# Writing out TensorE's loop over batches while the other engines keep theirs

**Trace summary.** How to read it: one execution, slowest core, us unless ns; L and a number is a source line. 1 busy time by engine, 2 the same in 40 slices (tenths; PEclk the granted TensorE clock), 3 DMA queues, 4 the chain that set the end, 5 groups by cost and what they waited for, 6 DMA issues and landing times.

```text
span 418.2 us, 8927 instructions
## 1 busy us (share of the span) xinstructions
PE 394.1 (94%) x3296; PEld 342.3 (82%) x3296; DVE 284.9 (68%) x593; ACT 193.2 (46%) x386; POOL 87.0 (21%) x137
## 2 busy tenths in 40 slices
PE   3669999999999998999999999799999999999995
PEld 1368788987899887998899888798889988997894
DVE  3566878678748975279847886287855788367873
ACT  2136765644545454354446345363454544552230
POOL 5610040005300242003400053000430004000142
PEclk9959999999999999899999999899999999999999
DMA  5600010002010010100100010100101000100002
GB/s 192 200 1 2 2 53 2 2 0 54 2 53 1 6 50 3 52 2 18 37 26 26 2 53 2 53 2 2 52 2 52 2 2 0 52 2 2 0 2 100
DMA packets 8279, 12.13 MB, mean 29 GB/s; under 512 B 1050, under 2 KB 6960, under 8 KB 8240
## 3 DMA queue, kind: packets, MB, share of 16 engines
q1 hardware_dynamic: 6288, 5.94, 4.3%
q0 software_dynamic: 1536, 4.33, 3.6%
q10 hardware_dynamic: 416, 1.28, 0.9%
HBM read 7.36 MB, written 4.19 MB: 28 GB/s over the span
## 4 chain that ended last, share of the span: by engine, by line
PE 93%; DVE 2%; issue 2%; ACT 2%; DMA 1%; SPq 0%; ACTq 0%; DVEq 0%
PE ps L369 87%; PE ps L433 4%; PE ps L395 2%; ACT k_group L682 1%; DMA h<-in_ua_t 1%; DVE V L1000 1%; DVE y_lo L884 0%; ACT y_hi L682 0%; DVE h L865 0%; ACT L758 0%; DVE wqkv_lo L994 0%; PE ps L400 0%; SPq L259 0%; ACT h L682 0%; ACT round_hi L682 0%
## 5 line engine op out<-in xcount | busy, mean ns | idle before, releaser
L947 DVE TENSOR_TENSOR wts<-ps,cst 128x512 f32<-128x512 f32 x128 | 82.1, 683 | 6.8 <-PE ps L369 5.7
L369 PE MATMUL ps<-wqkv_hi,y_hi 128*128 128x352 f32 x192 | 69.2, 360 | 7.1 <-issue 4.6
L369 PE MATMUL ps<-wo_hi,at_hi 128*128 128x256 f32 x256 | 73.7, 288 | 0.0
L682 ACT ACTIVATE at_hi<-ps 128x512 fp32r<-128x512 f32 x64 | 38.3, 598 | 75.7 <-PE ps L369 75.6
L369 PE MATMUL ps<-wo_lo,at_hi 128*128 128x256 f32 x256 | 72.1, 282 | 0.0
L369 PE MATMUL ps<-wo_hi,at_lo 128*128 128x256 f32 x256 | 71.9, 281 | 0.0
L323 POOL TENSOR_TENSOR ln_ve<-ln_mv,cst 128x2 f32<-128x2 f32 (+1 forms) x33 | 6.4, 193 | 310.3 <-DVE ln_mv L877 282.8
L369 PE MATMUL ps<-wts,V 128*64 128x128 f32 x1024 | 70.0, 279 | 0.0
L369 PEld LDWEIGHTS ps<-wts,V 128*64 128x64 f32 x1024 | 54.6, 136 | 16.0 <-issue 11.3
L369 PE MATMUL ps<-wqkv_lo,y_hi 128*128 128x352 f32 x192 | 64.1, 334 | 0.0
L369 PE MATMUL ps<-wqkv_hi,y_lo 128*128 128x352 f32 x192 | 64.1, 334 | 0.0
(11 more groups left out here) (85 smaller groups left out, 619.6 us busy)
## 6 DMA issues: line engine op xcount, KB each, us to landing
out_h<-outb SPq DMA_DIRECT2D x7, 512.0 KB, 2.8
V<-in_wqkv ACTq DMA_DIRECT2D x1, 1056.0 KB, 5.3
outb<-in_wo SPq DMA_DIRECT2D x1, 1024.0 KB, 7.9
emb<-in_table,idx_cur POOLq DMA_INDIRECT x32, 2.9
raw_ff<-in_wff SPq DMA_DIRECT2D x1, 256.0 KB, 2.9
out_h<-outb SPq DMA_DIRECT2D x1, 256.0 KB, 2.1
out_h<-outb SPq DMA_DIRECT2D x2, 128.0 KB, 1.7
cst<-in_consts ACTq DMA_DIRECT2D x1, 198.5 KB, 2.5
```

The costliest lines, as they stand in the source:

```text
L369: return nc.tensor.matmul(*args, skip_group_check=True, **kw)
L682: return nc.scalar.activation(dst, src, ACT.Copy)
L947: tt(wts[:, c % 2, g * HG:(g + 1) * HG, :], ps[:, 5 + n % 2, :].rearrange("p (h t) -> p h t", t=P), causal.unsqueeze(1).to_broadcast([P, H ...
```

**Old kernel.**

- time, median of 3 (lowest, highest): 418.37 us (415.83, 418.41)
- the profiled execution, its own time: 420.03 us
- its span in the profile: 418.2 us
- mean granted TensorE clock: 0.978
- PE busy: 394.1 us, 94%
- PEld busy: 342.3 us, 82%
- DVE busy: 284.9 us, 68%
- ACT busy: 193.2 us, 46%
- POOL busy: 87.0 us, 21%
- chain that ended last, share on PE: 93%

**Computes.**

```python
def reference(x, ...):          # x: 8 batches of 512 tokens, D = 256, H = 16 heads of E = 64
    h = W[x] + 2 * (lora_B @ lora_A[:, x])                 # embedding with a low-rank addition
    y = layernorm(h)
    q, k = tanh(y @ W_Q) * (PI / 4), tanh(y @ W_K) * (PI / 4)   # one number for each head
    V = y @ W_V
    heads = cos(q) * cumsum(cos(k) * V) + sin(q) * cumsum(sin(k) * V)
    denom = cos(q) * cumsum(cos(k)) + sin(q) * cumsum(sin(k)) + 1e-6
    h = h + einsum('deh,bthe->btd', W_O, heads / denom)
    w = W_ff + up_aux @ (lora_up @ (lora_down @ down_aux))
    return h + layernorm(h) @ w.T + b
```

**Change tried.** TensorE's call of `iterations` is replaced by a Python loop that writes `run` out for each of the eight batches, with a constant batch number. The instructions that do arithmetic on the chip, their order and their operands are the same; the waits inside batches 1 to 6 are for constants, and there is no loop register and no jump back. In `run`, code that asks for a fixed batch now sees one in all eight. SyncE, GpSimd, VectorE and ScalarE keep their loops.

```diff
--- before.py
+++ after.py
@@ -663,7 +663,9 @@
                         between(b, c, 2 * half + 1, first, last)
                 if not last:
                     misc_read.clear()
-            iterations(pe, run)
+
+            for n in range(BATCHES):
+                run(Batch(n), n == 0, n == BATCHES - 1)
 
             e = Batch(BATCHES - 1)
             turn_y(1, e, 0)
```

**Effect.** Change in run time: -1.5%.

| | before | after |
|---|---|---|
| median of 4 runs | 418.19 us (415.83 to 418.41) | 411.42 us (411.27 to 411.62) |
| ratio | | 0.985 [0.982, 0.989] |
| profiled execution, its own time | 420.03 us | 411.27 us |
| its span | 418.2 us | 409.4 us |
| mean granted clock in it | 0.978 | 0.992 |

Of the kernel after, first the page: the span, the granted clock in 40 slices, and the queue that loads instructions.

What follows compares the result with a forecast made beforehand. The prediction took TensorE to bound the kernel. Pauses of 4.6 us plus lost clock of 3.4 us made 8.0 us, so 418.4 - 8.0 = 410.4 us, range 408.4 to 413.0.

Steps and rivals of the forecast that it cites:

- TensorE sets the end, so the pauses are paid in full: Between 173.6 and 263.6 us TensorE is busy 89.98 of 90 us, so time taken from it shortens the end one for one.
- The pause belongs to the jump, 4.56 us: At TensorE's two jumps back, pauses of 2.45 and 2.11 us vanish in straight code, saving 4.56 us.
- Clock after the pauses, 3.4 us: In the 8 us after each pause, granted clock 0.79 costs 1.7 us, twice 3.4 us, all regained.
- The clock falls with the pause, and without pauses there is no fall: Behind TensorE's two jumps, each pause also costs clock, 0.79 against 1.00; without pauses no fall was expected.
- Constants in place of register waits add little: In TensorE's batches, constant waits should add little: with registers too, qkv matmuls follow weighted sums at 0.27, then 0.16 us.
- A longer program starves the instruction fetch, the way to 418 us or more: Rival, held unlikely: TensorE's longer program starves its fetch; two equal pauses elsewhere, with their clock, give 418 us, three 422.
- The jumps of the other engines are cheap: At the loop starts of engines that still loop, jumps look cheap: VectorE starts its next pass's first copy without idle time.

**Why the prediction was right in direction and range, and a microsecond too low.**

**Main cause: TensorE no longer stands still at its two long jumps back, and no longer loses the clock that sometimes fell behind them.** Before, TensorE stood still for 2.45 and 2.11 us where its loop body of two batches began anew; written out, the same two matmuls follow each other at 0.12 us, and the median fell from 418.19 to 411.42 us, by 6.8 us. With a loop of two passes left and the other batches written out, so one jump back, one pause of 2.30 us remained and the kernel took 414.81 us. With two waits of 2.24 and 2.23 us put into the written-out program by a semaphore alone, it took 418.36 us, the time of before.

**TensorE sets the end, so the pauses are paid in full: held.** It was busy 89.98 of 90 us between the two pauses before. After the change it is busy 8.00 of 8 us behind both places, so no engine that still loops makes it wait there.

**The pause belongs to the jump, 4.56 us: held, and sharper than predicted.** With three loops of one pass each (register waits kept, loops entered and left, no jump taken) the kernel took 411.24 us. With three short jumps at each of two places added to the change, around one transpose, it took 413.33 us, 1.9 us more, all of it in the extra passes of 0.25 us. So among these kernels it takes a jump over a long way. Here that is a body of two batches, of which 90 us hold 794 matmuls and 792 weight loads in the profile; no jump of a length between was measured. The queue that loads instructions moved 31 packets with two long jumps, 29 with one, 26 with none or with short ones only, so a long jump loads more than the same work in straight code. The Trainium skill, Runtime: NRT & Kernel Launch, section Instruction fetch mechanics, says that a taken branch to a target outside the engine's window of instructions makes it fetch the target before it can go on. By that, the traces agree: a pause of 2.1 to 2.45 us at the far jumps, none at the near ones. They also show a packet of instructions at each far jump: it starts 0.25 us before the last matmul ahead of the pause, takes 1.43, 1.09 and 1.25 us, and the pause is 2.45, 2.11 and 2.30 us, 1.0 us longer each time. So TensorE's pause goes with this one transfer. That the packet holds the target of the jump is inferred, and what fills the other 1.0 us stays open.

**Clock after the pauses, 3.4 us: the step that was mis-sized.** The prediction took 1.7 us of lost clock behind each pause from one profiled execution and subtracted both from the median. That execution took 420.03 us, 1.8 us above the median of 418.19; it happened to have a fall behind both pauses. In the written-out program with two waits put in, two equal pauses of one execution, 2.24 and 2.23 us, had a granted clock of 0.79 over the 8 us behind the first and 1.00 behind the second. So a pause of this length sometimes costs clock and sometimes doesn't, and the time of a kernel with two pauses spreads: 18 further runs of before took 415.66 to 420.23 us (four of them, 419.35 us and more, at the granted clock of 0.978 of the profiled execution), while all four runs of the change lie within 0.35 us. Between the medians 6.8 - 4.6 = 2.2 us are left for the clock, not 3.4, and that is why 411.42 us was measured and 410.4 predicted (the starting point of 418.4, 0.2 us above the later median, took a little of the miss away). The pauses are slightly larger counted from start to start: 2.73 and 2.39 us lie between matmuls that follow each other at 0.12 us without a jump, so the jumps cost 4.9 us in all, which leaves 1.9 us for the clock. The Trainium skill, TensorE: Matmul & The Clock Gate, section "What's actually happening", says that the clock has two states only, 1.2 and 2.4 GHz, set by how busy the array has been. The traces agree: matmuls of 352 columns start 0.29 us apart in one and 0.16 us in the other.

**The clock falls with the pause, and without pauses there is no fall: held, but not every pause brings one.** With a semaphore wait in place of the jump the matmuls behind the first pause ran at 0.29 us pitch just as before, so neither the jump nor the loading of code is needed for the fall. A store of 512 KB that crosses these stretches is there in the kernel after too, at a clock of 1.00.

**Constants in place of register waits add little: held.** The kernel that keeps the register waits is as fast (411.24 against 411.42 us).

**A longer program starves the instruction fetch, the way to 418 us or more: did not happen.** No idle time of TensorE is put down to "issue" after the change, and the instruction queue moved less (0.43 MB against 0.51 MB). In the kernel before, its packets came 10 to 18 us apart in all three passes, with more at the jumps, so the loop had its body loaded anew for each pass anyway.

**The jumps of the other engines are cheap: held as far as TensorE feels it.** VectorE starts its first copy of batch 3 at 165.87 us, without idle time, and still has 1.66 us to spare after it. ScalarE starts its next copy out of PSUM (the matmuls' output memory) at 166.12 us, released by the matmul before it.

**What to carry to other kernels.**

When an engine that sets the end shows idle time "issue" once per pass of a hardware loop, at the loop's first instruction, price it from the trace at that place and write the loop out for that engine alone; the engines off the path can keep theirs. Register waits and short loops were no reason to do so here; a long taken jump was. And when a pause is followed by slow matmuls, take the clock's part from several executions and not from the profiled one: compare that execution's time with the median before adding what its trace shows.

**What the runs showed of the hardware that I had not expected.**

- The fall of the clock behind a pause of 2.2 us is not certain. Behind two equal pauses in one execution the granted clock was 0.79 and 1.00, and ten runs of that kernel spread over 2.3 us (417.30 to 419.58), against 0.7 us in four runs of the same kernel without the waits.
- A pause removed is also spread removed: before, 18 runs lay within 4.6 us; with no pause, four runs within 0.35 us.
- The pause at a long jump is 1.0 us longer than one packet of the instruction queue: 2.45, 2.11 and 2.30 us with packets of 1.43, 1.09 and 1.25 us.
- A hardware loop around one transpose costs about 0.25 us a pass, jump included, where the jump over a body of two batches costs 2.1 to 2.45 us.
